# Expert 1 of a routed mixture is split by ScalarE and VectorE inside the routed steps, and no longer by GpSimd ahead of them

## What was changed

GpSimd splits only expert 0, whose four raw pieces are now loaded without a wait between them. Expert 1 is loaded raw in one transfer behind the store of batch 2 and split by the jobs of steps 0 to 3; the jobs of experts 2 and 3 move to steps 4 to 7 and 8 to 11. The tile table takes this up: expert 1 starts at tile 5 at the earliest, expert 2 at tile 9, expert 3 at 13. The table is 62 columns long and no longer 58.

```diff
@@ -24,7 +24,7 @@
 RING = 4
 
 
-RT = 56
+RT = 60
 RC = RT + 2
 IDLE = (PW + 7) // 8 * 8
 SLOT = [IDLE + n * WC for n in range(RING)]
@@ -201,11 +201,11 @@
         row_idx = sb("row_idx", [P, RC], U32)
         row_w = sb("row_w", [P, RC], F32)
         passed = sb("passed", [P, RC, E - 1], F32, at=masks_at)
-        assert RC * (E - 1) <= 2 * TT * E + P + 32
+        assert RC * (E - 1) <= 2 * TT * E + P + 64
         stepped = sb("stepped", [P, RC, E - 1], F32, at=scores_at)
         assert RC * (E - 1) <= 4 * TT * E
-        tile_f = sb("tile_f", [P, 5, RC], F32, at=counts_at + 4 * 32)
-        assert 5 * RC + 32 <= 3 * TT * E
+        tile_f = sb("tile_f", [P, 5, RC], F32, at=counts_at + 4 * 64)
+        assert 5 * RC + 64 <= 3 * TT * E
         tile_i = sb("tile_i", [P, 2, RC], I32)
         tile_tab = sb("tile_tab", [P, 4, RC], I32)
         IN_RING, JOB, JOB_LO, JOB_RAW = range(4)
@@ -335,13 +335,9 @@
                 sp.wait_ge(s_xn_st[k], 16 + 16 * TT // 2)
 
 
-            for e in range(2):
-                for n in range(PIECES):
-                    if (e, n) == (1, 0):
-                        sp.wait_ge(s_shared, PARTS)
-                    at, src = SLOT[2 + e] + n * PW, (2 + e) * WC + n * PW
-                    sp.dma_start(raw_l[:, at:at + PW], wall[:, src:src + PW]).then_inc(s_wraw[n], 16)
-                    sp.wait_ge(s_wraw[n], 16 * (e + 1))
+            for n in range(PIECES):
+                at, src = SLOT[2] + n * PW, 2 * WC + n * PW
+                sp.dma_start(raw_l[:, at:at + PW], wall[:, src:src + PW]).then_inc(s_wraw[n], 16)
             store_x2(B - 2, TT - TB + 1)
 
             def load_raw(e):
@@ -349,18 +345,20 @@
                 at = SLOT[(e + 2) % RING]
                 sp.dma_start(raw_l[:, at:at + WC], wall[:, (e + 2) * WC:(e + 3) * WC]).then_inc(s_raw, 16)
 
+            load_raw(1)
             sp.wait_ge(s_y, TT)
+            sp.wait_ge(s_raw, 16)
             load_raw(2)
             store_x2(B - 1, YACC)
             sp.wait_ge(s_y, Y0)
-            sp.wait_ge(s_raw, 16)
+            sp.wait_ge(s_raw, 32)
             load_raw(3)
 
             sp.wait_ge(s_route, 1)
             for e in range(4, E):
                 done = sp.value_load(first_i[0:1, e - 3:e - 2], min_val=Y0 + 1, max_val=Y0 + RT)
                 wait_alone(sp, s_y, done)
-                sp.wait_ge(s_raw, 16 * (e - 2))
+                sp.wait_ge(s_raw, 16 * (e - 1))
                 load_raw(e)
             n_used = sp.value_load(used[0:1, :], min_val=LT, max_val=RT)
             wait_alone(sp, s_added, n_used * 16 + 32)
@@ -451,18 +449,15 @@
                 rstd_2(b, 2)
 
 
-            for e in range(2):
-                if e == 1:
-                    pool.wait_ge(s_out, 16 * (B - 1))
-                for n in range(PIECES):
-                    at, src = SLOT[2 + e] + n * PW, (2 + e) * WC + n * PW
-                    pool.dma_start(ring_h[:, at:at + PW], wall[:, src:src + PW]).then_inc(s_whi[n], 16)
-                for n in range(PIECES):
-                    at = SLOT[2 + e] + n * PW
-                    pool.wait_ge(s_wraw[n], 16 * (e + 1))
-                    pool.wait_ge(s_whi[n], 16 * (e + 1))
-                    gp.tensor_tensor(ring_l[:, IDLE + at:IDLE + at + PW], raw_l[:, at:at + PW], f(ring_h[:, at:at + PW]),
-                                     ALU.subtract).then_inc(s_wlo, 1)
+            for n in range(PIECES):
+                at, src = SLOT[2] + n * PW, 2 * WC + n * PW
+                pool.dma_start(ring_h[:, at:at + PW], wall[:, src:src + PW]).then_inc(s_whi[n], 16)
+            for n in range(PIECES):
+                at = SLOT[2] + n * PW
+                pool.wait_ge(s_wraw[n], 16)
+                pool.wait_ge(s_whi[n], 16)
+                gp.tensor_tensor(ring_l[:, IDLE + at:IDLE + at + PW], raw_l[:, at:at + PW], f(ring_h[:, at:at + PW]),
+                                 ALU.subtract).then_inc(s_wlo, 1)
 
 
             def gather(t):
@@ -633,7 +628,7 @@
                 hidden_silu(t + (2 * TT + 1))
                 gT_hi(t + 2 * TT)
                 at = act.value_load(tile_tab[0:1, JOB, bass.ds(t, 1)], min_val=0, max_val=SLOT[-1] + WC - PW)
-                landed = act.value_load(tile_tab[0:1, JOB_RAW, bass.ds(t, 1)], min_val=16, max_val=16 * (E - 2))
+                landed = act.value_load(tile_tab[0:1, JOB_RAW, bass.ds(t, 1)], min_val=16, max_val=16 * (E - 1))
                 wait_alone(act, s_h3, t + (2 * TT + 2))
                 xT_hi(t + 2)
                 wait_alone(act, s_raw, landed)
@@ -646,6 +641,7 @@
             act.wait_ge(s_tab, 1)
             act.wait_ge(s_route, 1)
             act.wait_ge(s_idle, 1)
+            act.wait_ge(s_out, 16 * (B - 1))
             with act.Fori(0, LT // 4) as j:
                 for k in range(4):
                     routed(j * 4 + k, k % 2)
@@ -870,18 +866,17 @@
                 return ap[:, e:e + 1]
 
             v.memset(col(first_p, 0), 0.0)
-            v.memset(ready_p[:, 2:4], 1.0 - PIECES)
+            v.memset(ready_p[:, 0:4], 1.0)
             link(v.tensor_scalar(short[:, :], ntile[:, :], float(-PIECES), None, ALU.add), base)
-            link(v.tensor_copy(col(first_p, 1), col(short, 0)), base)
-            for e in range(2, E):
+            for e in range(1, E):
                 if e >= 4:
                     link(v.scalar_tensor_tensor(out=col(ready_p, e), in0=col(first_p, e - 3), scalar=-1.0 - PIECES, in1=col(ready_p, e - 1),
                                                 op0=ALU.add, op1=ALU.max), base)
                 link(v.scalar_tensor_tensor(out=col(first_p, e), in0=col(first_p, e - 1), scalar=col(short, e - 1), in1=col(ready_p, e),
                                             op0=ALU.add, op1=ALU.max), base)
-            v.scalar_tensor_tensor(out=begin[:, 2:E], in0=iota_e[:, 2:E], scalar=float(PIECES), in1=ready_p[:, 2:E], op0=ALU.mult, op1=ALU.add)
+            v.scalar_tensor_tensor(out=begin[:, 1:E], in0=iota_e[:, 1:E], scalar=float(PIECES), in1=ready_p[:, 1:E], op0=ALU.mult, op1=ALU.add)
             link(v.scalar_tensor_tensor(out=first[:, :], in0=iota_e[:, :], scalar=float(PIECES), in1=first_p[:, :], op0=ALU.mult, op1=ALU.add), base)
-            link(v.tensor_scalar(begin[:, 2:E], begin[:, 2:E], -1.0 - PIECES, None, ALU.add), base)
+            link(v.tensor_scalar(begin[:, 1:E], begin[:, 1:E], -1.0 - PIECES, None, ALU.add), base)
             link(v.tensor_scalar(first_r[:, :], first[:, :], float(P), None, ALU.mult), base)
 
             link(v.tensor_tensor(cnt[:, :, :], incl[:, :, :], cnt[:, :, :], ALU.subtract), base)
@@ -934,18 +929,18 @@
             expert, done, begun, piece, in_job = (tile_f[:, n, :] for n in range(5))
             link(passed_by(first[:, 1:E], E - 1), base)
             link(v.tensor_reduce(expert, passed[:, :, :], AX, ALU.add), base)
-            link(passed_by(begin[:, 2:E], E - 2), base)
-            v.tensor_reduce(done, passed[:, :, 0:E - 2], AX, ALU.add)
+            link(passed_by(begin[:, 1:E], E - 1), base)
+            v.tensor_reduce(done, passed[:, :, :], AX, ALU.add)
             v.tensor_scalar(first_i[:, :], first[:, :], float(Y0), None, ALU.add)
             v.memset(short[:, 0:1], 0.0)
-            link(v.tensor_tensor(short[:, 1:E - 2], begin[:, 3:E], begin[:, 2:E - 1], ALU.subtract), base)
-            link(v.tensor_tensor(stepped[:, :, 0:E - 2], passed[:, :, 0:E - 2], over(short[:, 0:E - 2], RC), ALU.mult), base)
-            link(v.tensor_reduce(begun, stepped[:, :, 0:E - 2], AX, ALU.add), base)
+            link(v.tensor_tensor(short[:, 1:E - 1], begin[:, 2:E], begin[:, 1:E - 1], ALU.subtract), base)
+            link(v.tensor_tensor(stepped[:, :, :], passed[:, :, :], over(short[:, 0:E - 1], RC), ALU.mult), base)
+            link(v.tensor_reduce(begun, stepped[:, :, :], AX, ALU.add), base)
             shared_step(5)
             tiles_one_hot(1)
 
             v.tensor_scalar(tile_i[:, 0, :], expert, 2.0, None, ALU.add)
-            v.tensor_scalar(tile_i[:, 1, :], done, 3.0, None, ALU.add)
+            v.tensor_scalar(tile_i[:, 1, :], done, 2.0, None, ALU.add)
             v.tensor_scalar(tile_tab[:, JOB_RAW, :], done, 16.0, None, ALU.mult)
             link(v.tensor_tensor(piece, iota_t[:, :], begun, ALU.subtract), base)
             link(v.tensor_scalar(tile_i[:, :, :], tile_i[:, :, :], 3, None, ALU.bitwise_and), base)
@@ -1183,7 +1178,7 @@
             xh, xl = (x[:, :, :].rearrange("p c n -> p (c n)") for x in (xT_h, xT_l))
             pe.wait_ge(s_xT_l, 1)
             pe.wait_ge(s_silu, 2 * TT + 1)
-            pe.wait_ge(s_wlo, 2 * PIECES)
+            pe.wait_ge(s_wlo, PIECES)
             up(0, r, xh, xl)
             turn_g(2 * TT - 1)
             up(1, r, xh, xl)
```

## The program it belongs to

```python
x = x + tanh(g_xattn) * xattn(layernorm(x), ctx)
X = layernorm(x).reshape(2048, 512)
scores = sigmoid(X @ gate_w.T)
_, idx = top_k(scores + router_bias, 2)
w = take_along_axis(scores, idx, axis=1)
w = w / sum(w, axis=1)
gate = zeros((2048, 8)).at[arange, idx].set(w)
y = einsum('eth,ehd->etd', silu(X @ W1) * (X @ W3), W2)
out = einsum('etd,te->td', y, gate) + shared(X)
x = x + tanh(g_ffn) * out
```

## The kernel as it stood

| | us |
|---|---|
| median of three runs (650.03 to 652.13) | 651.56 |
| the profiled execution, its own time | 651.01 |
| its span | 649.2 |
| TensorE busy | 580.8 (89%) |
| VectorE busy | 315.6 (49%) |
| GpSimd busy | 191.0 (29%) |
| share of TensorE in the chain of waits | 66% |
| share of VectorE in the chain of waits | 9% |

### Profiler output for the unedited kernel

The page is one execution under the profiler, slowest core; times in us unless marked ns, Lnnn a source line. Parts: engine busy times, 40 slices in busy tenths (PEclk is TensorE's granted clock), DMA queues, the critical chain, the costliest instruction groups (busy, mean ns, idle before and its releaser), DMA issues.

```text
span 649.2 us, 11336 instructions
## 1 busy us (share of the span) xinstructions
PE 580.8 (89%) x3226; PEld 522.9 (81%) x3227; DVE 315.6 (49%) x666; ACT 235.6 (36%) x469; POOL 191.0 (29%) x178
## 2 busy tenths in 40 slices
PE   3576999999999999998848989999999999999991
PEld 2455898888988898888747879989899898999890
DVE  2425446444644554448869334444444444444441
ACT  1624442244413451321100224544444443544441
POOL 4864003000200000223340304344344343344341
PEclk9657999999999999998968989999999999999997
DMA  6983200200002000275603254466534755435441
GB/s 215 313 270 124 105 0 1 98 0 0 0 32 97 0 0 0 77 265 170 238 1 139 66 204 74 89 203 166 132 66 82 216 119 158 90 65 86 77 71 27
DMA packets 22438, 67.16 MB, mean 103 GB/s; under 512 B 2768, under 2 KB 3024, under 8 KB 21648
## 3 DMA queue, kind: packets, MB, share of 16 engines
q0 software_dynamic: 10928, 29.45, 20.4%
q1 hardware_dynamic: 11488, 37.44, 16.4%
HBM read 48.27 MB, written 18.61 MB: 103 GB/s over the span
## 4 chain that ended last, share of the span: by engine, by line
PE 66%; DMA 13%; DVE 9%; issue 5%; POOL 4%; ACT 2%; SPq 0%; ACTq 0%; POOLq 0%; DVEq 0%
PE bank L1019 39%; PE bank L1051 18%; DMA out<-ysb,row_idx 5%; DMA xs<-xn_dram,row_idx 4%; PE bank L1026 3%; DMA acc<-x 3%; PE bank L1041 3%; PE bank L1176 2%; POOL ring_l L431 2%; POOL out L490 1%; PE bank L1160 1%; DVE st L718 1%; DMA ring_h<-wall 1%; ACT ysb L644 1%; DVE tile_hot L914 1%
## 5 line engine op out<-in xcount | busy, mean ns | idle before, releaser
L490 POOL DMA_INDIRECT out<-ysb,row_idx x37 | 69.2, 1870 | 155.7 <-ACT ysb L644 132.9
L1019 PE MATMUL bank<-ring_h,xT_h 128*128 x304 | 102.5, 337 | 3.8 <-issue 2.2
L1019 PE MATMUL bank<-ring_h,xT_l 128*128 x304 | 98.7, 325 | 0.0
L1019 PE MATMUL bank<-ring_l,xT_h 128*128 x304 | 98.4, 324 | 0.0
L1019 PE MATMUL bank<-ring_h,xTs_h 128*128 128x352 f32 (+2 forms) x272 | 91.1, 335 | 0.0
L1051 PE MATMUL bank<-ring_h,gT_h 128*128 (+3 forms) x207 | 83.6, 404 | 7.3 <-DVE gT_l L696 7.3
L1019 PE MATMUL bank<-ring_h,xTs_l 128*128 128x352 f32 (+2 forms) x272 | 88.1, 324 | 0.0
L1019 PE MATMUL bank<-ring_l,xTs_h 128*128 128x352 f32 (+2 forms) x272 | 88.1, 324 | 0.0
L1051 PE MATMUL bank<-ring_l,gT_h 128*128 (+3 forms) x207 | 82.1, 397 | 0.0
L1051 PE MATMUL bank<-ring_h,gT_l 128*128 (+3 forms) x207 | 81.9, 396 | 0.0
L997 DVE TENSOR_TENSOR ring_l<-raw_l,ring_h x37 | 48.2, 1303 | 39.5 <-ACT ring_h L641 38.1
(11 more groups left out here) (186 smaller groups left out, 1000.7 us busy)
## 6 DMA issues: line engine op xcount, KB each, us to landing
raw_l<-wall SPq DMA_DIRECT2D x6, 2196.0 KB, 8.2
ring_h<-wall POOLq DMA_DIRECT2D x16, 549.0 KB, 5.1
raw<-wall SPq DMA_DIRECT2D x8, 549.0 KB, 3.6
raw_l<-wall SPq DMA_DIRECT2D x8, 549.0 KB, 3.4
acc<-x SPq DMA_DIRECT2D x4, 1024.0 KB, 6.4
xn_dram<-rows SPq DMA_DIRECT2D x16, 256.0 KB, 2.0
out<-acc SPq DMA_DIRECT2D x4, 1024.0 KB, 4.9
ctx_f<-ctxT SPq DMA_DIRECT2D x4, 512.0 KB, 4.7
```

The source lines that it names most:

```text
L490: pool.indirect_dma_start(out, bass.IndirectOffsetOnAxis(row_idx[:, t:t + 1], 0), ysb[:, t % 2, :], None, compute_op=ALU.add).then_inc(s_a ...
L1019: o = t_.matmul(out, s, m, start=(n == 0), stop=(n == 3 * len(pairs) - 1))
```

## Expected

From 322.8 to 335.0 us, VectorE's building of tile_hot was taken to bound the kernel. The terms, -6.5 - 2.2 - 1.5 + 1.0 = -9.2 us, gave 642.4 us, range 639.5 to 646.5 us.

## On the chip

Change in run time: -1.1%.

Six runs of the kernel after have a median of 646.5 us (642.07 to 646.9), six of the kernel before 652.13 us (650.03 to 655.19). The ratio is 0.9887, with a 95% interval from 0.9861 to 0.9913: faster by 5.7 to 9.1 us. The forecast was 642.4 us. The profiled execution of the kernel after took 646.9 us, with a span of 644.8 us against 649.2 us; that pair lies 4.4 us apart, less than the ratio says, since the times of this kernel scatter: the six runs lie at 642.1 us (two) and 646.4 to 646.9 us (four), and the profiled one is the slowest of them.

The account below looks back on a forecast made before the run.

Parts of the forecast that it names:

- VectorE's building of `tile_hot` bounds the kernel there, and GpSimd's split of expert 1 holds it up: From 322.8 to 335.0 us, VectorE and GpSimd hold each other up; without the split 6.5 us less, on the path.
- TensorE keeps its clock behind the shorter wait: Behind the wait for tile_hot, cut from 8.30 to some 2.4 us, TensorE probably keeps its clock: about 2.2 us less.
- GpSimd done with expert 0 by 298 us: Pieces loaded without waits let GpSimd finish earlier; the 2.37 us cast would take 0.2 us: up to 2.2, counted 1.5.
- The wider table: Table columns grow by 7%: 0.3 us on first tile_hot, 0.5 on counts of passed tiles, 0.2 elsewhere: 1.0 us more.
- No idle steps: Routed steps stay 37, since experts 1, 2 and 3 begin at tiles 6, 10 and 18, above the new floors.
- The rival: Tile numbers misread: later start of experts 1 and 2 adds two idle steps of 6.7 us, about 655.8 us; slower 0.02.

## Looking back

### Why the prediction was right in direction and main term, and too high in its gain

The change takes expert 1's split away from GpSimd, where it ran beside VectorE's building of the tile tables, and gives it to the routed steps. The prediction said 9.2 us faster. Measured were 646.5 against 652.13 us in the medians, 5.6 us apart, with a ratio of 0.9887 (0.9861 to 0.9913), some 7 us; 646.5 us is the upper bound of the range that was given. Point by point, with the two profiled executions (4.4 us apart in span):

- **VectorE's building of `tile_hot` bounds the kernel there, and GpSimd's split of expert 1 holds it up, -6.5 us: right.** This is the main cause of the measured gain. Three operations that build the table of tiles took 3.12, 3.30 and 3.41 us beside GpSimd's subtractions and take 1.18 to 1.19 us without them, and the stretch from the product before them to TensorE's start is 6.2 us shorter. With four GpSimd subtractions of the same size put back alone, without any load, the kernel took 652.97 us, ratio to the kernel before 1.0015 (1.0001 to 1.0029): all of the gain was gone. The wait is for a whole instruction of the other engine. With the four subtractions 20 us earlier, over operations of 0.2 to 0.3 us, those took 2.2 to 2.5 us each, as long as one subtraction, and the kernel took 656.61 us. The Trainium skill says so in "SBUF — State Buffer", section "Who interferes with whom": the pair of ports that VectorE and GpSimd share is an exclusive lock, not a split of bandwidth. The traces agree with it, with these 2.2 to 2.5 us.
- **TensorE keeps its clock behind the shorter wait, -2.2 us: this step failed in the profiled pair.** The wait did shrink, from 8.30 to 2.09 us, but the granted clock fell to 0.50 behind it all the same, and the 16 products took 2.80 us, not 1.75 to 2.0 us; that stretch gave 0.5 us, not 2.2. Behind another wait of 2.2 us, at 313 us, where it had stayed at 1.00 before, it fell as well and cost 1.6 us. The term came out at +1.1 us. In a second profile of the same kernel the clock stayed up at both places: there the stretch gave 2.1 us and the other wait cost nothing, which is the term as predicted. So it is a matter of chance in each execution; I had taken one level for certain from one trace. With both waits filled by spare transposes the clock stayed at 1.00 throughout 316 to 341 us.
- **GpSimd done with expert 0 by 298 us, so that the cast of 2.37 us under its last split takes 0.2 us, -1.5 us: right in kind and size.** From the down products ahead of the ranking to those behind it, it took 30.4 us before and 28.8 and 28.9 us in the two profiles after: -1.6 and -1.5 us. The way there was not quite the one predicted. The cast gave 1.0 us (2.37 to 1.35 us) and still ended with GpSimd's last split, so GpSimd still set when VectorE's ranking of the tokens could go on. GpSimd's splits of expert 0 now follow each other without a gap (9.95 us for the four), but they start at 289.4 us and not at 287.5 us and end at 299.3 us, for 300.2 us before; 0.8 us of the later start was there ahead of the loads. GpSimd starts when the raw weights have landed. With all loads issued together the DMA engines were busy for the whole of 288 to 292 us (share 1.02), before for 0.54 of it; that this makes the first piece late was not tested. The 0.2 us of the prediction are those of another cast of the same size; no run here shows this one without GpSimd.
- **The wider table, +1.0 us: right in kind, 0.7 us in size.** The first four table operations grew by 0.07 us each, the counts of passed tiles by 0.4 us together. With the table back at 58 columns 0.2 us of these 0.4 us remained; the counts also compare with one expert more than before.
- **Missing from the sum: the tail, +1.1 us.** The prediction put nothing there. The bound on the steps rose from 56 to 60, and the code skips the steps that are not used one by one at the end. From the start of the last indirect add to the end of the span it took 12.8 us before and 13.9 us after; with the bound back at 56 it took 12.7 us. All eight profiled executions agree: 12.7 to 12.8 us in the three with 56, 13.9 to 14.0 us in the five with 60. I had looked for the bound's cost in the width of the table alone.
- **No idle steps, 37 as before: right.** From the first routed product to the last add the two kernels differ by 0.2 us. The rival, two idle steps and 655.8 us, did not come.

In the first profiled pair the two misses are most of the gap in the sum: clock +1.1 for -2.2, tail +1.1 for 0, together 4.4 us of the 4.8 us between 9.2 us and 4.4 us. The rest is 0.8 us that the execution after was behind ahead of the ranking, where the change does not act, less 0.4 us by which the other terms came out better. This holds for that pair and not for the medians. In the second profile of the same kernel the clock term came out as predicted, and the span was still only 1.0 us shorter, since it was 1.4 us more behind ahead of the ranking and its routed steps took 0.7 us more. Of the terms of the change only the tail, 1.1 us, is missing from the sum in both. With the two waits filled and the bound at 56 the kernel took 642.75 us, 3.6 us below the unchanged kernel after in the same comparison (646.33 us), and the two intervals of the ratio do not meet. Either edit alone left the ratio where it was (0.9886 with the waits filled, 0.989 with the bound at 56, 0.9887 without either). That is consistent with both misses, but the times do not separate them, and what the clock costs on average stays open. Why the times lie in two groups some 4 us apart stays open as well; with the waits filled they still did. A third wait of TensorE, of 2.2 us or a little more behind the first routed step, is a likely part: where the clock stayed up behind it the routed steps took 264.9 and 265.3 us, elsewhere 266.6 to 267.3 us.

### What to carry to other kernels

Look for VectorE operations whose duration differs between calls of the same shape, and for what GpSimd runs beside them: short VectorE operations beside long GpSimd ones lose the most, since each can wait for a whole GpSimd instruction (four subtractions cost 8.5 us over operations of 0.2 to 0.3 us, 5.2 us over operations of 1.2 us). Moving work off GpSimd is worth the time of the VectorE operations it held up on the path, not GpSimd's own busy time (14.1 us here, for some 6 us). Count what a larger bound costs at the end, in skipped iterations (1.1 us for four steps here), and give a gain from the TensorE clock in a wait of 2 us a chance, not a certainty.

### What the runs showed of the hardware that I had not expected

- A VectorE operation with one tensor input was held too: a tensor_scalar of 128x128 with float32 in and out took 2.40 us beside GpSimd's subtraction and 0.29 us without; a memset (0.17 us) and an operation with a PSUM operand (0.51 us) were not held. The Trainium skill, "SBUF — State Buffer", section "Who interferes with whom", says that copies, casts and `tensor_scalar` can enter a mode with two ports, in which they contend with GpSimd. That would take in this one, though no run here shows the mode.
- GpSimd was held as well: four subtractions took 12.06 us beside the long table operations of 1.1 us, and 9.95 us at expert 0's split.
- Two waits of TensorE of 2.1 and 2.3 us were followed by half the clock in one execution and by the full clock in another of the same kernel; over all profiled executions half the clock followed five of ten such waits.
